# Loads issued inside the first pass, one pair's rows placed by two transfers, the biases turned by one product

## The chip, the core and the metric

The kernel runs on one core of a Trainium2 chip. The core has a matrix engine (PE), a vector engine (DVE), an activation engine (ACT), a general engine (POOL) and a queue engine (SP) that here only issues DMA transfers. Each engine works through its own instructions in order and waits on semaphores. The metric is the time on the device in microseconds (us), lower is better.

## The reference

```python
x = L0_attn_u                              # (16, 512, 128), float32
xn = _layernorm(x, axis=-1)
x = x + _L0_attn_ref(xn, ...) + _L0_ffn_ref(xn, ...)
...
# _L0_attn_ref: RMS norm, project to 64 states, a decaying sum over time, project back
u = _rmsnorm(u, norm_w)
h = dts[:, None] * a[:, None] ** t[None, :]
u_proj = jnp.einsum('bti,is->bst', u, Bmat)
x = conv(u_proj, flip(h))                  # causal, per state
y = jnp.einsum('bts,so->bto', x, C) + D
...
# _L0_ffn_ref: two layers of
h = shift_token(x); q, k, v = split(h @ wqkv)
q, k = rotary_xpos(l2norm(q) * qs, l2norm(k) * ksc)
x = x + local_attention(q, k, v) @ wo      # windows of 64, 8 heads of 64
h = shift_token(x)
h = (h - mu) / jnp.sqrt(var + 1e-05) * lg + lb
a, g = jnp.split(h @ w1 + b1, 2, axis=-1)
x = x + (a * jax.nn.gelu(g, approximate=False)) @ w2 + b2
```

## The kernel before

There are 16 sequences of 512 tokens, and two programs run one after the other, with a barrier between them.

`first_pass` handles the sequences in 8 pairs (`m`, with `g` 0 or 1 inside a pair). For each pair DVE takes statistics (`statistics`, `variances`), POOL turns them into scales and shifts (`inverse_deviations`, which ends with the `pow` for the RMS norm), ACT normalises (`normalise`), PE transposes (`turn_normalised`, L520), ACT copies the transposed rows to `xnT` (`copy_turned`, L471), and SP places them by DMA in `xT`, where the second program reads them (`place_xT`, L232 and L233). PE also projects (`project`, L529), DVE scales (`scale_drive`), PE transposes (`turn_drive`, L538), DVE scans over time (`scan`), PE projects back (`outputs`, L549), DVE adds to `u` (`add_sums`), and SP stores the sum (`store_sums`). `xnT` is a single buffer for the two sequences of a pair: the copy of pair m waits until the DMAs of pair m-1 have landed:

```python
wait(act, xT_in, 4 * 16 * m)
nc.scalar.copy(xnT[:, g], p_x[g][:, :]).then_inc(xnT_ready, 1)
```

The order on PE is a loop over steps n: `outputs(n-3)`, `turn_normalised(n-1, 0)`, `turn_drive(n-2)`, `turn_normalised(n-1, 1)`, `project(n-1, ·)`. On DVE a step is `statistics(n)`, `add_sums(n-3)`, `scale_drive(n-2)`, `variances(n)`, `scan(n-2)`. The distance from `outputs` of one pair to `outputs` of the next is called a step below.

Besides, the first pass prepares the weights: ACT rounds them, POOL or DVE takes the rest (`rest_of_wqkv`, `rest_of_wo`, `rest_of_w2`), and PE makes the bias of the hidden layer in `fold` (L563, L564), where for each of 12 blocks one product multiplies `w1_raw` by `ln_b` and a second one turns the row `b1_row` into a column. `fold` stands at the end of step 6. SP has issued all loads of `u` and of the weights before it issues the first `place_xT`.

`layer_steps` does the two layers in 32 steps, software-pipelined, with a hand-written order on each engine. ACT loads the table set for exp before its first step (L1026) and once in each step (L1021, after the gelu of the sequence two steps back).

Of the kernel before, what the change touches and what calls it, by code (L numbers as in the profile page):

```python
# [26 lines left out]
P = 128  # L27
NB = 16
SEQ = 512
# [5 lines left out]
WIN = 64  # L35
# [7 lines left out]
HB = 3  # L43
# [5 lines left out]
SETTINGS = 6  # L49
# [77 lines left out]
def first_pass(nc, ctx, i, u_tok, acc_tok, w):  # L127
# [18 lines left out]
    b1_row = sb("b1_row", [1, LAYERS * 2 * HID])  # L146
    one = sb("one", [1, 1])
# [56 lines left out]
    hidden += [(b1_row[:, :], i["b1"].rearrange("l (a h) -> a (l h)", a=1))]  # L204
# [17 lines left out]
    def _(sp):  # L222
# [3 lines left out]
        def place_xT(m, g):  # L226

            if not there(m):
                return
            at = (2 * m + g) * (SEQ + 1)  # L230
            wait(sp, xnT_ready, 2 * m + g + 1)
            sp.dma_start(w["xT"][0:WIN, at:at + SEQ], xnT[0:WIN, g]).then_inc(xT_in, 16)  # L232
            sp.dma_start(w["xT"][WIN:P, at + 1:at + 1 + SEQ], xnT[WIN:P, g]).then_inc(xT_in, 16)  # L233
# [17 lines left out]
        for b in range(6, 8):  # L251
            load(b)
        for dst, src in outs:
            sp.dma_start(dst, src).then_inc(out_in, 16)
        for b in range(8, 10):
            load(b)
        for dst, src in hidden:
            sp.dma_start(dst, src).then_inc(hidden_in, 16)
        for b in range(10, 12):
            load(b)  # L260
        for dst, src in last_in:
            sp.dma_start(dst, src).then_inc(late_in, 16)
        for b in range(12, NB):
            load(b)
        for n in range(PAIR_STEPS + 3):
            store_sums(n - 3)
            place_xT(n - 1, 0)
            place_xT(n - 1, 1)
        sp.wait_ge(xT_in, 4 * 16 * PAIR_STEPS)
# [3 lines left out]
    def _(pool):  # L273
# [48 lines left out]
        pool.memset(one[:, :], 1.0).then_inc(set_up, 1)  # L322
# [9 lines left out]
        inverse_deviations(5)  # L332
        rest_of_w2()
        inverse_deviations(6)
        inverse_deviations(7)
        rest_of_wqkv(1)
# [120 lines left out]
    def _(act):  # L457
# [9 lines left out]
        def copy_turned(m, g):  # L467
            act.wait_ge(xn_turned, 2 * m + g + 1)
            wait(act, projected, 2 * (m - 1) + g + 1)
            wait(act, xT_in, 4 * 16 * m)  # L470
            nc.scalar.copy(xnT[:, g], p_x[g][:, :]).then_inc(xnT_ready, 1)  # L471
# [24 lines left out]
        for m in range(PAIR_STEPS):  # L496
            for g in range(2):
                normalise(m, g)
            for g in range(2):
                copy_turned(m, g)  # L500
            if m == 2:
                round_wqkv(0)
            if m == 3:
                round_wo()
                round_w2()
            if m == 4:
                round_w1(0)
                round_w1(1)
            if m == 5:
                round_wqkv(1)  # L510

    @block.tensor
    def _(pe):
# [40 lines left out]
        def fold():  # L554

            pe.wait_ge(hidden_in, 16 * len(hidden))
            pe.wait_ge(set_up, SETTINGS)
            for l in range(LAYERS):
                for j in range(HB):
                    for a in range(2):  # L560
                        at = a * HID + HM * j
                        to = p_fold[0:HROWS[j], l, a, j:j + 1]
                        nc.tensor.matmul(to, w1_raw[:, l, at:at + HROWS[j]], ln_b[:, l:l + 1], start=True, stop=False)  # L563
                        last = nc.tensor.matmul(to, b1_row[:, 2 * HID * l + at:2 * HID * l + at + HROWS[j]], one[:, :],  # L564
                                                start=False, stop=True)
# [4 lines left out]
        for n in range(PAIR_STEPS + 3):  # L570
# [6 lines left out]
            if n == 6:  # L577
                fold()


def layer_steps(nc, ctx, acc_tok, out_tok, w):
# [277 lines left out]
    def _(act):  # L859
# [113 lines left out]
        def step(s, layer):  # L973
# [47 lines left out]
            act.preload_act_table_set(EXP_TABLES)  # L1021
# [4 lines left out]
        act.preload_act_table_set(EXP_TABLES)  # L1026
# [595 lines left out]
```

## Time and profile before

| | |
|---|---|
| median of 3 runs | 1402.01 us (1401.1 to 1404.5) |
| the profiled execution | 1404.44 us, span 1402.3 us |
| busy in the span | PE 93%, DVE 90%, POOL 77%, ACT 66% |
| first pass | 0 to 115.7 us |
| layer steps | 115.7 us to the end |

The span is the part of the execution that the profile's clock covers; 2.1 us lie around it. A busy share is a mean over both programs, and the matrix engine's 93% comes from the layer steps. The change touches almost only the first 115.7 us, so what is read below are stretches of it. In the timeline a row gives the start and the busy length of a group of instructions, and in square brackets how long the engine had been idle before it and what released it. A float32 product shows as two matmul records and two weight loads.

### The profile page before, as it was taken

How to read it: one execution, taken by the hardware profiler on the slowest of the kernel's cores; microseconds unless marked ns; L12 is line 12 of the kernel's file. 1: busy time of each engine (PE TensorE's matmuls, PEld its weight loads, DVE VectorE, ACT ScalarE, POOL GpSimd, SP SyncE). 2: the span in 40 equal slices, each digit the busy share in tenths (PEclk: the TensorE clock that was granted, in tenths of full speed). 3: DMA queues.
4: the chain of work that ended last, by engine and by line, in shares of the span. 5: the costliest groups of instructions: out<-in, count | busy, mean ns of one | idle time of the engine just before them, and what ended most of it. 6: DMA issues, size and time to landing. Idle time of an engine off the chain costs nothing.

```text
span 1402.3 us, 41596 instructions
## 1 busy us (share of the span) xinstructions
PE 1300.8 (93%) x14384; PEld 1065.4 (76%) x14384; DVE 1258.8 (90%) x2438; ACT 925.8 (66%) x1853; POOL 1076.1 (77%) x1236
## 2 busy tenths in 40 slices
PE   2695899999999999999999999999999999999974
PEld 2684688888888878888888888788888888878863
DVE  4535899999999999999999999999999999999972
ACT  2633577667677677777667766776766766767752
POOL 5533788888888888888888888888888888888861
PEclk9857999999999999999999999999999999999997
DMA  7432110101110111101011101111111111111100
GB/s 225 133 91 64 28 29 20 26 19 26 26 22 19 26 26 26 26 20 25 19 28 28 24 21 42 41 41 41 34 40 34 41 30 28 39 41 41 41 17 23
DMA packets 159937, 55.18 MB, mean 39 GB/s; under 512 B 122207, under 2 KB 157065, under 8 KB 159882
## 3 DMA queue, kind: packets, MB, share of 16 engines
q1 hardware_dynamic: 158970, 54.29, 16.1%
q8 instruction: 33, 0.54, 0.2%
q10 hardware_dynamic: 912, 0.17, 0.1%
q14 instruction: 22, 0.18, 0.0%
HBM read 12.49 MB, written 8.39 MB: 15 GB/s over the span
## 4 chain that ended last, share of the span: by engine, by line
PE 73%; DVE 10%; issue 6%; ACT 2%; POOL 1%; DVEq 1%; POOLq 0%; ACTq 0%
PE p_s L1299 7%; PE p_s L1289 6%; PE p_o L1310 4%; PE p_t L1316 4%; PE p_t L1251 4%; PE p_k L1310 4%; DVE rot L1038 3%; PE p_k L1260 3%; PE p_s L1281 2%; PE p_key L1229 2%; PE p_q L1316 2%; PE p_q L1229 2%; PE p_v L1230 2%; PE p_v L1229 2%; PE p_v L1231 2%
## 5 line engine op out<-in xcount | busy, mean ns | idle before, releaser
L787 POOL TENSOR_TENSOR qk_n<-rot 128x1024 f32<-128x1024 f32 x128 | 306.3, 2393 | 9.1 <-DVE rot L1038 8.6
L796 POOL TENSOR_TENSOR qk_n<-qk_n,rn 128x1024 f32<-128x1024 f32 x128 | 244.0, 1907 | 10.0
L804 POOL TENSOR_TENSOR oT_lo<-oT,oT_hi 128x512 fp32r<-128x512 f32 x128 | 164.8, 1289 | 10.6 <-ACT oT_hi L914 10.4
L1069 DVE TENSOR_REDUCE mx<-p_s 128x4 f32<-128x512 f32 x256 | 171.7, 681 | 0.5
L1076 DVE TENSOR_TENSOR below<-p_s,mx 128x512 f32<-128x512 f32 x256 | 169.1, 681 | 1.1
L899 ACT ACTIVATE probs<-p_s 128x512 f32<-128x512 f32 x256 | 145.9, 596 | 30.3 <-PE p_s L1299 23.7
L1038 DVE TENSOR_TENSOR rot<-p_q,turns 128x1024 f32<-128x1024 f32 x128 | 154.7, 1208 | 5.3 <-ACT sq L875 4.5
L1038 DVE TENSOR_TENSOR rot<-p_key,turns 128x1024 f32<-128x1024 f32 x128 | 155.4, 1214 | 1.4 <-POOL qk_n L787 1.3
L1048 DVE TENSOR_REDUCE ss<-sq 128x16 f32<-128x1024 f32 x128 | 155.0, 1211 | 1.0
L1299 PE MATMUL p_s<-ident,below 128*128 128x128 f32 x1024 | 149.2, 273 | 4.9 <-DVE below L1076 4.0
L907 ACT COPY oT<-p_t 128x512 f32<-128x512 f32 x128 | 74.4, 581 | 103.2 <-PE p_t L1316 103.2
L875 ACT ACTIVATE sq<-p_key 128x512 f32<-128x512 f32 x128 | 77.1, 602 | 98.7 <-PE p_key L1231 52.5
L1299 PEld LDWEIGHTS p_s<-ident,below 128*128 128x128 f32 x1024 | 122.7, 141 | 23.6 <-DVE below L1076 5.2
L1289 PE MATMUL p_s<-kT,qT 64*64 64x128 f32 x4096 | 134.0, 269 | 0.0
L875 ACT ACTIVATE sq<-p_q 128x512 f32<-128x512 f32 x128 | 76.7, 599 | 80.9 <-PE p_q L1231 77.6
L1289 PEld LDWEIGHTS p_s<-kT,qT 64*64 64x64 f32 x4096 | 121.2, 133 | 8.8
L1310 PEld LDWEIGHTS p_o<-v_mix,probs 128*64 128x64 f32 x1024 | 69.2, 137 | 39.6 <-issue 39.2
L830 POOL TENSOR_TENSOR g_lo<-gated,g_hi 114x512 fp32r<-114x512 f32 x64 | 82.5, 1289 | 17.3 <-ACT g_hi L971 17.3
L1063 DVE COPY qT<-p_t 128x512 f32<-128x512 f32 x128 | 88.5, 691 | 5.0 <-PE p_t L1251 3.1
L1310 PE MATMUL p_o<-v_mix,probs 128*64 128x65 f32 x1024 | 86.1, 227 | 4.1 <-issue 1.5
L1316 PE MATMUL p_t<-ident,o_tok 128*128 128x128 f32 x512 | 79.5, 278 | 9.0 <-DVE o_tok L1086 5.1
L1310 PE MATMUL p_o<-v_own,probs 128*64 128x65 f32 x1024 | 87.0, 228 | 0.0
(188 smaller groups left out, 3846.2 us busy)
## 6 DMA issues: line engine op xcount, KB each, us to landing
v_mix<-v_own SPq DMA_DIRECT2D x224, 128.0 KB, 2.7
u<-in_u SPq DMA_DIRECT2D x16, 256.0 KB, 5.3
xT<-xnT SPq DMA_DIRECT2D x32, 128.0 KB, 2.5
first_sums<-u SPq DMA_DIRECT2D x16, 256.0 KB, 2.6
acc<-first_sums SPq DMA_DIRECT2D x16, 256.0 KB, 3.2
out<-acc SPq DMA_DIRECT2D x16, 256.0 KB, 2.7
wqkv_raw<-in_wqkv SPq DMA_DIRECT2D x2, 768.0 KB, 8.9
w_raw<-in_w SPq DMA_DIRECT2D x2, 341.0 KB
```

The lines of the kernel that those rows point to most:

```text
L787: nc.gpsimd.tensor_tensor(qk_n[:, r % 2].rearrange("p a (h d) -> p a h d", h=2), rot[:, 0].rearrange("p a (h d) -> p a h d", h=2), rot_swa ...
L796: nc.gpsimd.tensor_tensor(qk_n[:, r % 2], qk_n[:, r % 2], rn[:, r % 2].unsqueeze(2).to_broadcast([P, 2 * HEADS, DH]), ALU.mult).then_inc(q ...
L804: nc.gpsimd.tensor_tensor(oT_lo[:, :, at], oT[:, r % 2], oT_hi[:, :, at].bitcast(F32), ALU.subtract).then_inc(o_lo_ready, 1)
L875: nc.scalar.activation(sq[:, HEADS * part:HEADS * (part + 1), :].rearrange("p h d -> p (h d)"), (p_q, p_key)[part][:, :], ACT.Square).then ...
L1038: nc.vector.tensor_tensor(rot[:, :, HEADS * part:HEADS * (part + 1), :], heads.unsqueeze(1).to_broadcast([P, 2, HEADS, DH]), w["turns"][:, ...
L1048: nc.vector.tensor_reduce(ss[:, :, 0], sq[:, :, :], AX.X, ALU.add).then_inc(ss_sum, 1)
L1069: nc.vector.tensor_reduce(mx[:, g, :], p_s[g][:, :, :], AX.X, ALU.max).then_inc(max_done[g], 1)
L1076: nc.vector.tensor_tensor(below[g][:, :, :], p_s[g][:, :, :], mx[:, g, :].unsqueeze(2).to_broadcast([P, PAIRS, P]), ALU.subtract).then_inc ...
L1289: last = nc.tensor.matmul(p_s[g][own, j, :], qT[rows, j, own], kT[rows, j, at:at + P], start=False, stop=True, skip_group_check=True)
L1299: last = nc.tensor.transpose(p_s[g][:, j, :], below[g][:, j, :], w["ident"][:, :])
L1310: last = nc.tensor.matmul(p_oh[g][own, j, :], probs[g][:, j, own], v[:, r, 2 * j + g, :], start=True, stop=True, skip_group_check=True)
L1316: last = nc.tensor.transpose(dst[:, P * c:P * (c + 1)], src(c), w["ident"][:, :])
```

## The change

SP no longer issues all loads ahead. It issues those of the first four pairs, of the rotary tables and of `wqkv`, and then in step n the placement of pair n-1, the loads of pair n+3, one group of weights (`wo` at n = 1, `w1` with the biases at n = 2, `w2` and the rest at n = 3), and the store of pair n-3. `place_xT` moves both sequences of a pair in two transfers of 64 partitions, where four of half the size stood, and waits for both copies. `b1` is loaded as 12 rows by six small transfers (one before), and one product with the identity turns them all; the 12 products with `ln_b` are added on top, and `fold` stands one step earlier. ACT rounds `w2` three pairs later, POOL takes the rest of `w2` last and the rest of `wqkv` of layer 1 ahead of the last `inverse_deviations`. The table set for exp is loaded at the end of ACT's first pass, and not in the first two layer steps.

```diff
@@ first_pass @@
-    b1_row = sb("b1_row", [1, LAYERS * 2 * HID])
-    one = sb("one", [1, 1])
+    b1_rows = sb("b1_rows", [LAYERS * 2 * HB, HM])
...
-    hidden += [(b1_row[:, :], i["b1"].rearrange("l (a h) -> a (l h)", a=1))]
+    b1_all = i["b1"].rearrange("l (a h) -> a (l h)", a=1)
+    for k in range(2 * LAYERS):
+        full = HB if k < 2 * LAYERS - 1 else HB - 1
+        hidden.append((b1_rows[HB * k:HB * k + full, :], b1_all[0, HID * k:HID * k + full * HM].rearrange("(j p) -> j p", p=HM)))
+    at = HID * 2 * LAYERS - HROWS[-1]
+    hidden += [(b1_rows[HB * 2 * LAYERS - 1:HB * 2 * LAYERS, 0:HROWS[-1]], b1_all[:, at:at + HROWS[-1]]),
+               (b1_rows[HB * 2 * LAYERS - 1:HB * 2 * LAYERS, HROWS[-1]:HM], b1_all[:, 0:HM - HROWS[-1]])]
@@ SP @@
-        def place_xT(m, g):
+        def place_xT(m):
...
-            at = (2 * m + g) * (SEQ + 1)
-            wait(sp, xnT_ready, 2 * m + g + 1)
-            sp.dma_start(w["xT"][0:WIN, at:at + SEQ], xnT[0:WIN, g]).then_inc(xT_in, 16)
-            sp.dma_start(w["xT"][WIN:P, at + 1:at + 1 + SEQ], xnT[WIN:P, g]).then_inc(xT_in, 16)
+            to = w["xT"][:, 2 * m * (SEQ + 1):2 * (m + 1) * (SEQ + 1)].rearrange("p (g c) -> p g c", g=2)
+            wait(sp, xnT_ready, 2 * m + 2)
+            sp.dma_start(to[0:WIN, :, 0:SEQ], xnT[0:WIN, :, :]).then_inc(xT_in, 16)
+            sp.dma_start(to[WIN:P, :, 1:SEQ + 1], xnT[WIN:P, :, :]).then_inc(xT_in, 16)
...
-        for b in range(6, 8):
-            load(b)
-        for dst, src in outs:
-            sp.dma_start(dst, src).then_inc(out_in, 16)
-        for b in range(8, 10):
-            load(b)
-        for dst, src in hidden:
-            sp.dma_start(dst, src).then_inc(hidden_in, 16)
-        for b in range(10, 12):
-            load(b)
-        for dst, src in last_in:
-            sp.dma_start(dst, src).then_inc(late_in, 16)
-        for b in range(12, NB):
-            load(b)
         for n in range(PAIR_STEPS + 3):
+            place_xT(n - 1)
+            if there(n + 3):
+                load(2 * n + 6)
+                load(2 * n + 7)
+            if n == 1:
+                for dst, src in outs:
+                    sp.dma_start(dst, src).then_inc(out_in, 16)
+            if n == 2:
+                for dst, src in hidden:
+                    sp.dma_start(dst, src).then_inc(hidden_in, 16)
+            if n == 3:
+                for dst, src in last_in:
+                    sp.dma_start(dst, src).then_inc(late_in, 16)
             store_sums(n - 3)
-            place_xT(n - 1, 0)
-            place_xT(n - 1, 1)
-        sp.wait_ge(xT_in, 4 * 16 * PAIR_STEPS)
+        sp.wait_ge(xT_in, 2 * 16 * PAIR_STEPS)
@@ POOL @@
-        pool.memset(one[:, :], 1.0).then_inc(set_up, 1)
...
         inverse_deviations(5)
+        inverse_deviations(6)
+        rest_of_wqkv(1)
+        inverse_deviations(7)
         rest_of_w2()
-        inverse_deviations(6)
-        inverse_deviations(7)
-        rest_of_wqkv(1)
@@ ACT @@
-            wait(act, xT_in, 4 * 16 * m)
+            wait(act, xT_in, 2 * 16 * m)
...
                 round_wo()
-                round_w2()
...
+            if m == 6:
+                round_w2()
+        act.preload_act_table_set(EXP_TABLES)
@@ PE, fold @@
-            pe.wait_ge(set_up, SETTINGS)
+            nc.tensor.matmul(p_fold[0:HM, :, :, :].rearrange("p l a j -> p (l a j)"), b1_rows[:, :],
+                             w["ident"][0:LAYERS * 2 * HB, 0:LAYERS * 2 * HB], start=True, stop=False, skip_group_check=True)
...
-                        to = p_fold[0:HROWS[j], l, a, j:j + 1]
-                        nc.tensor.matmul(to, w1_raw[:, l, at:at + HROWS[j]], ln_b[:, l:l + 1], start=True, stop=False)
-                        last = nc.tensor.matmul(to, b1_row[:, 2 * HID * l + at:2 * HID * l + at + HROWS[j]], one[:, :],
-                                                start=False, stop=True)
+                        last = nc.tensor.matmul(p_fold[0:HROWS[j], l, a, j:j + 1], w1_raw[:, l, at:at + HROWS[j]], ln_b[:, l:l + 1],
+                                                start=False, stop=True, skip_group_check=True)
...
-            if n == 6:
+            if n == 5:
                 fold()
@@ layer_steps, ACT @@
-            act.preload_act_table_set(EXP_TABLES)
+            if there(s - 2):
+                act.preload_act_table_set(EXP_TABLES)
...
-        act.preload_act_table_set(EXP_TABLES)
         act.wait_ge(zeroed, 6)
```

The instruction order of SP in the first pass, before. Each row is one transfer or a run of like ones (`x2`); `w_raw` is `w1` or `w2`.

```order
L224 DMA u<-in_u 128x4x128 x2
L254 DMA wo_raw<-in_wo 128x4x128 x2
L224 DMA u<-in_u 128x4x128 x2
L258 DMA w_raw<-in_w 128x682 x2
...
L224 DMA u<-in_u 128x4x128 x4
L232 DMA xT<-xnT 64x512 [waits xnT_ready]
L233 DMA xT<-xnT 64x512
L232 DMA xT<-xnT 64x512 [waits xnT_ready]
```

The same place now.

```order
L230 DMA u<-in_u 128x4x128 x2
L238 DMA xT<-xnT 64x2x512 [waits xnT_ready]
L239 DMA xT<-xnT 64x2x512
L230 DMA u<-in_u 128x4x128 x2
L264 DMA wo_raw<-in_wo 128x4x128 x2
L238 DMA xT<-xnT 64x2x512 [waits xnT_ready]
L239 DMA xT<-xnT 64x2x512
L230 DMA u<-in_u 128x4x128 x2
L267 DMA w_raw<-in_w 128x682 x2
```

The first placement has moved from behind 41 transfers to behind 16, and everything that follows a placement on SP now waits with it. The queue also shows this at step 3 of the new kernel, where eight small and middling transfers and two stores stand between two placements.

```order
L238 DMA xT<-xnT 64x2x512 [waits xnT_ready]
L239 DMA xT<-xnT 64x2x512
L230 DMA u<-in_u 128x4x128 x2
L270 DMA q_mask_raw<-in_q_mask 128x256
L270 DMA d_col<-in_D 128x1
L270 DMA b<-in_b 128x1
...
L247 DMA first_sums<-u 128x4x128 [waits acc_ready] x2
L238 DMA xT<-xnT 64x2x512 [waits xnT_ready]
L239 DMA xT<-xnT 64x2x512
```

On PE, the bias products, before (the first of twelve pairs of products) between the projections and the outputs of step 7:

```order
-L529 MATMUL p_proj<-b_mat,xnT 128x64 x8
-L563 MATMUL p_fold<-ln_b,w_raw 114x1
-L564 MATMUL p_fold<-one,b_row 114x1
-L563 MATMUL p_fold<-ln_b,w_raw 114x1
-L564 MATMUL p_fold<-one,b_row 114x1
```

and now, one step earlier:

```order
+L533 MATMUL p_proj<-b_mat,xnT 128x64 x8
+L561 MATMUL p_fold<-ident,b_rows 114x12
+L567 MATMUL p_fold<-ln_b,w_raw 114x1 x4
+L567 MATMUL p_fold<-ln_b,w_raw 113x1 x2
+L567 MATMUL p_fold<-ln_b,w_raw 114x1 x4
+L567 MATMUL p_fold<-ln_b,w_raw 113x1 x2
+L553 MATMUL p_y<-c_mat,states 128x128 x8
```

24 products have become 13.

## Rows read from the trace of the kernel before

**Rows 1.** Windows of PE: length, busy, matmul records, granted clock, DMA share, GB/s.
```profile
core 0: us, PE busy (x), PEclk, DMA share, GB/s
30.00:40.00 10.00, 0.00 (x0) 1.00 0.58 168
48.40:62.00 13.60, 9.55 (x89) 1.00 0.61 165
62.00:99.60 37.60, 35.66 (x180) 0.50 0.31 82
```

**Rows 2.** Timeline 17 to 42 us: start, length, engine, line, names, count, [idle before <-releaser].
```profile
17.08 0.59 ACT L471 COPY xnT<-p_x 128x512 f32<-128x512 f32 x1 [0.73 <-PE p_x L520]
...
23.20 0.50 SPq L262 DMA_DIRECT2D q_mask_raw<-in_q_mask  x1
...
23.68 3.19 ACT L463 ACTIVATE xn<-u,u_shift,rstd 128x128 f32<-128x128 f32 x8 [6.01 <-POOL u_shift L285]
...
27.14 1.06 PE L520 MATMUL p_x<-ident,xn 128*128 128x128 f32 x4
...
27.73 1.26 SPq L262 DMA_DIRECT2D w_raw<-in_w  x2
...
29.03 5.27 SPq L224 DMA_DIRECT2D u<-in_u  x4
...
31.28 0.25 POOL L285 TENSOR_SCALAR u_shift<-small 128x8 f32<-128x8 f32 x1
...
36.43 0.60 SPq L233 DMA_DIRECT2D xT<-xnT  x1
...
40.58 1.07 ACT L471 COPY xnT<-p_x 128x512 f32<-128x512 f32 x2 [13.71 <-DMA xT<-xnT]
...
41.21 3.67 PE L529 MATMUL p_proj<-b_mat,xnT 128*128 128x64 f32 x16 [13.01 <-ACT xnT L471]
```

**Rows 3.** Timeline of PE: L549, one row for each pair, pairs 0 to 6.
```profile
44.82 2.08 PE L549 MATMUL p_y<-c_mat,states 64*128 64x128 f32 x16
...
51.72 1.16 PE L549 MATMUL p_y<-c_mat,states 64*128 64x128 f32 x16
...
57.86 1.16 PE L549 MATMUL p_y<-c_mat,states 64*128 64x128 f32 x16
...
66.91 2.08 PE L549 MATMUL p_y<-c_mat,states 64*128 64x128 f32 x16
...
87.27 2.08 PE L549 MATMUL p_y<-c_mat,states 64*128 64x128 f32 x16
...
96.57 2.08 PE L549 MATMUL p_y<-c_mat,states 64*128 64x128 f32 x16
...
103.47 1.16 PE L549 MATMUL p_y<-c_mat,states 64*128 64x128 f32 x16
```

**Rows 4.** Timeline around `fold`: its first and last weight loads, and ACT after it.
```profile
75.97 0.51 PEld L563 LDWEIGHTS p_fold<-ln_b,w_raw 128*114 128x114 f32 x2
...
86.81 0.45 PEld L564 LDWEIGHTS p_fold<-one,b_row 1*113 1x113 f32 x2
...
90.43 0.59 ACT L471 COPY xnT<-p_x 128x512 f32<-128x512 f32 x1 [12.39 <-PE p_x L520]
```

**Rows 5.** Timeline of POOL: first and last instruction of one `inverse_deviations`, then `rest_of_wqkv(1)`.
```profile
91.96 0.24 POOL L278 TENSOR_SCALAR small<-mv 128x8 f32<-128x8 f32 x1 [15.09 <-DVE mv L392]
...
95.56 1.67 POOL L293 TENSOR_TENSOR rms<-small,exponent 128x8 f32<-128x8 f32 x1
...
97.20 3.44 POOL L315 TENSOR_TENSOR wqkv_lo<-wqkv_raw,wqkv_hi 128x1536 fp32r<-128x1536 f32 x1
```

**Rows 6.** Timeline of ACT and DVE where the layer steps begin.
```profile
115.66 1.28 ACT L1026 ACT_TABLE_LOAD   x1 [13.27 <-PEq L118]
...
116.86 0.07 DVE L1217 MEMSET ss<- 128x16 f32 x1
...
116.97 0.62 ACT L868 CAST h_hi<-xT 128x512 fp32r<-128x512 f32 x1
...
132.17 1.28 ACT L1021 ACT_TABLE_LOAD   x1
```

More of the change, by code:

```diff
@@ L48 @@
 STEPS = LAYERS * NB
-SETTINGS = 6
+SETTINGS = 5
 def rotary_tables():
```

## The prediction

> **What bounds the kernel now.** I read the slices of the span first, then the windows of the matrix engine, then the timeline of the first 130 us, since the change leaves the layer steps almost alone. The first pass ends at 115.7 us of a span of 1402.3 us. It has three costs of different kinds.
>
> The first is a stall. Between 30 and 40 us PE ran nothing at all [rows 1]. The timeline shows why. ACT had normalised pair 1 by 26.87 us (23.68 + 3.19) and PE had transposed it by 28.2 us (27.14 + 1.06), but ACT's copy to `xnT` began only at 40.58 us, after 13.71 us of waiting for the placement of pair 0 [rows 2]. The copies of pair 0 had been done at 17.67 us. SP issued nothing for them until it was through with all loads, the last four of which kept it from 29.03 to 34.3 us. The fourth placement transfer went out at 36.43 us, and the copy followed 3.5 us after its issue ended. The projections of pair 1 therefore began at 41.21 instead of some 28.2 us.
>
> The second is the pace of a step, start of L549 to start of L549 [rows 3]. It was 6.1 us (51.72 to 57.86) at the upper level of TensorE's clock and 9.3 us (87.27 to 96.57) at the lower. At the lower level PE is busy nearly without a gap, so PE is the bound; the same products take 1.16 us at the upper level and 2.08 us at the lower. The granted clock stands at 0.50 from 62 to 99.6 us [rows 1], though PE was busy for 35.66 of these 37.6 us. Before 48 us the column prints 1.00, but L549 at 44.82 us took its long duration, so PE ran at 1.2 GHz there too. Of the six steps between the rows, the first two and the last were short (6.9, 6.1, 6.9), the others were not (9.1, 20.4, 9.3).
>
> The third is `fold`, inside the step of 20.4 us. It runs from 75.97 to 87.26 us, 11.3 us for 48 weight loads, 0.235 each, and it hides behind nothing: ACT, which had normalised the next pair long before, idled 12.39 us [rows 4].
>
> **The change part by part.**
>
> The order of SP and the placement. The first placement now waits only for the copies of pair 0 (17.67 us). I expect two issues of about 0.6 us and a landing some 3 us on, near 22 us. The copy of pair 1 is wanted at 26.9 us, so it no longer waits. PE can go on at 28.2 us instead of 41.21: **minus 13.0 us**. What is late next is the shift of pair 2, which POOL gives at 31.53 us [rows 2]; its normalised tiles come at 33.2 us, just as PE, which has projections (3.5 us) and outputs (2.1 us) to do from 28.2 on, ends these at 33.8 us. So the shift costs nothing, and 13.0 stands. From below: if that landing took as long as the whole queue needed, a repeat of the end of rows 2, 1 or 2 us come back. I take none.
>
> Every step's loads are now behind a placement. The loads of pair 6 go out with n = 3, three steps before DVE wants them, which is 18 us at the short pace; four loads needed 5.27 us just to be issued against a full queue. They stay hidden. The tighter place is the placement of pair 3, which stands behind two loads, the eight transfers that took SP from 23.20 to 28.99 us, and two stores, all behind the placement of pair 2 (about 38 us). That is some 8 us of issuing, hence 46 to 47 us, where a short step wants it at about 44 and a long one at 48. The cost is 0 to 2 us; I take **plus 0.3**. A transfer of twice the size adds a little to its landing, in the shadow of the 3.2 us in which ACT normalises.
>
> `fold`. 24 products become 13, each with two weight loads. L563 on 128 rows and L564 on one row cost the same [rows 4], so I price the identity product, with 12 columns instead of one, like the others: 26 loads at 0.235 are 6.1 us at the lower level, 5.2 saved; scaled by 1.16 to 2.08 they are 3.4 us at the upper level, 7.9 saved. `fold` now follows the outputs of pair 2, where the clock was still up before, at the end of step 5, so either may hold. I take the middle, **minus 6.6 us**. The extra five small transfers for the rows of `b1` are issued 20 us before `fold` wants them.
>
> The clock. The same products stand in the same order, so I expect as many short steps as before, three of six, and count 0. This is the widest unknown: each step that changes level moves the time by 3.2 us. The bounds are minus 9.6 us with no long step and plus 9.6 us with no short one.
>
> POOL's rest of `wqkv` ahead of the last `inverse_deviations`. One such block runs from 91.96 to 97.23 us, 5.3 us, and the subtraction takes 3.44 [rows 5], 8.7 together. In a long step (9.3) it hides; in a short one (6.1) the shift of pair 7 comes 2.6 us late, and with it ACT, PE and all that follow. 0 to 2.6, and I take **plus 0.6**. The work on `w2` that moves the other way (ACT after pair 3, POOL after pair 5) had slack before, so it gives back nothing; it ends up behind the last block, in the shadow of three steps.
>
> The table loads. The one at 115.66 us ends at 116.94, but DVE's fills end at 116.93 too and ACT waits for them, so its removal frees only some hundredths [rows 6]. Its new place, behind the last copy, is in idle time. The one at 132.17 us stands ahead of a logarithm in step 0, and the second like it in step 1; the rotations of DVE set the pace there. 0 to 2.6 us (twice 1.28), and I take **minus 0.3**, nearer the zero of the first.
>
> The sum: minus 13.0, plus 0.3, minus 6.6, 0, plus 0.6, minus 0.3, is minus 19.0 us. From the profiled 1404.4 us that gives 1385.4. The median of the runs lay 2.4 us below the profiled time, and I carry that over: **1383 us**.
>
> A rule that bears on the clock stands in the Trainium skill, page "TensorE: Matmul & The Clock Gate", section "Part 1: The HAM clock gate": the lower level is the default, and sustained activity of PE releases it. By that rule the removal of the one long idle stretch would leave PE at the upper level for the whole first pass. Rows 1 speak only half for it: the clock did rise after a busy stretch at 48 us, but it stayed down over a later one that was 95% busy.
>
> **The rivals.** *The clock stays up.* With the stall gone PE works from 25 us on nearly without a gap, and nothing lowers the clock. Then three more steps are short (minus 9.6) and `fold` costs 3.4 us (another minus 1.3): about 30 us gained, 1372 us. For it: the clock rose at 48 us straight after projections, outputs and transposes in a row, and the same row now comes at 28 us. Against it: 62 to 99.6 us. The Trainium skill's page named above speaks for this rival.
>
> *The clock stays down.* All six steps long and `fold` at 6.1 us: plus 9.6 and plus 1.4, about 8 us gained, 1394 us. For it: `fold`, with its one-column products, now stands in the middle of the pass.
>
> *The order on SP gives a new wait.* If placements sit behind loads in the queue in each of steps 2 to 5, copies are late by up to 2 us each, 8 us in all, and 1391 us remain. For it: the issue of four loads took 5.27 us when the queue was full. Against it: by 40 us the transfers have spare room (share 0.58) [rows 1].
>
> *Slower than before.* The loads of `u`, bound to the placements, come so late that DVE's statistics wait in every step. It takes over 19 us of waiting to get there. That needs each of the four late pairs to be 5 us late, so landings of over 20 us after their issue. Nothing in rows 2 is near it.
>
> *No change at all* would need a gain that the barrier between the programs swallows. SP's last store follows the last `add_sums` in both kernels, so the end of the first pass moves with it.
>
> **How the numbers follow.** The forecast, with three short steps give or take one, 0.72 (1377 to 1389). Clock up 0.08, clock down 0.09, new wait on SP 0.07, slower 0.02, no change 0.02. A measurement of this kernel can tell about 0.3%, 4.2 us, from no change. All cases but the last two are faster by more than that: 0.96 faster, 0.02 within, 0.02 slower. The range takes in one case's neighbours on each side, 1375 to 1391, and leaves out the ends at 1372 and 1394.
>
> **What would show it.** The copy of pair 1 should begin near 27 us with PE as its releaser, and the first L549 row near 32 us instead of 44.82. `fold` should be 26 weight loads in 3 to 6 us. No row of DVE's statistics should wait for a load. The shift of pair 7 should be late only where the clock is up. The barrier should fall at 96 to 97 us, and the layer steps should take what they took, within 1 us. I am wrong if a long wait of ACT for a placement stays, or if the clock differs in more than one step of six.

## The result, and the profile after

| | before | after |
|---|---|---|
| median | 1402.82 us (1399.36 to 1407.89, 6 runs) | 1394.04 us (1388.9 to 1399.8, 6 runs) |
| ratio after to before, 95% interval | | 0.9933 [0.9911, 0.9954] |
| the profiled execution | 1404.44 us, span 1402.3 | 1394.42 us, span 1392.5 |
| first pass ends | 115.66 us | 105.70 us |
| the rest of the span | 1286.6 us | 1286.8 us |

The kernel became faster, by 8.8 us where 19 were forecast, and the time lies 3 us above the end of the range. The whole difference is in the first pass. PE's rows of `outputs` (now L553) show it by steps, beside [rows 3]. The columns are start, length, engine, line, names and count.

```profile
33.01 1.16 PE L553 MATMUL p_y<-c_mat,states 64*128 64x128 f32 x16
...
39.80 1.16 PE L553 MATMUL p_y<-c_mat,states 64*128 64x128 f32 x16
...
48.23 2.08 PE L553 MATMUL p_y<-c_mat,states 64*128 64x128 f32 x16
...
68.03 2.08 PE L553 MATMUL p_y<-c_mat,states 64*128 64x128 f32 x16
...
77.32 2.08 PE L553 MATMUL p_y<-c_mat,states 64*128 64x128 f32 x16
...
86.62 2.08 PE L553 MATMUL p_y<-c_mat,states 64*128 64x128 f32 x16
...
93.52 1.16 PE L553 MATMUL p_y<-c_mat,states 64*128 64x128 f32 x16
```

The first row stands 11.8 us earlier. But the six steps are 6.8, 8.4, 19.8, 9.3, 9.3 and 6.9 us, 60.5 in all, where they were 6.9, 6.1, 9.1, 20.4, 9.3 and 6.9, 58.7 in all, although `fold` lies in them with half of its old length. So the stall went, `fold` shrank, and some 8 us came back inside the steps: 2.3 in the second step (8.4 where 6.1 stood) and 5.5 in the third (14.6 without `fold`, where 9.1 stood). The waits of the stretch say where (engine and line, whom it waited for, us in all, times, longest).

```profile
PE p_x L524 <- ACT xn L465: 25.3, 6, 16.6
...
ACT xnT L473 <- DMA xT<-xnT: 9.7, 2, 8.4
```

Before, ACT waited once for a placement, 13.7 us. Now it waits twice, 1.24 us for that of pair 2 and 8.43 us for that of pair 3, and PE stood still behind these waits for 0.95 and 4.94 us. The timeline of SP around the second:

```profile
44.67 0.75 SPq L270 DMA_DIRECT2D w_raw<-in_w  x2
45.46 1.86 SPq L270 DMA_DIRECT2D b<-in_b  x1
47.36 1.22 SPq L270 DMA_DIRECT2D w_raw<-in_w  x2
48.63 3.54 SPq L247 DMA_DIRECT2D first_sums<-u  x2
52.22 0.78 SPq L238 DMA_DIRECT2D xT<-xnT  x1
53.04 0.62 SPq L239 DMA_DIRECT2D xT<-xnT  x1
```

and of the engines that wait for it:

```profile
53.24 1.06 PE L524 MATMUL p_x<-ident,xn 128*128 128x128 f32 x4
...
58.60 1.07 ACT L473 COPY xnT<-p_x 128x512 f32<-128x512 f32 x2 [8.43 <-DMA xT<-xnT]
...
59.24 3.67 PE L533 MATMUL p_proj<-b_mat,xnT 128*128 128x64 f32 x16 [4.94 <-ACT xnT L473]
62.84 0.55 PE L561 MATMUL p_fold<-ident,b_rows 12*114 12x12 f32 x2
63.32 4.77 PE L567 MATMUL p_fold<-ln_b,w_raw 128*114 128x1 f32 x24
68.03 2.08 PE L553 MATMUL p_y<-c_mat,states 64*128 64x128 f32 x16
```

The placement of pair 3 was expected on the queue at 46 to 47 us. It went out at 52.22: one one-column load alone (`b<-in_b`, which is `b2`) held SP for 1.86 us and the two stores held it for 3.54. Its data landed 5 us later, and the copy followed at 58.60.

A slow issue could mean that the DMA engines are full. They were not. The DMA view of 44 to 54 us has 40 slices of 0.25 us: the busy share of the 16 DMA engines in tenths, what they moved, and below it the issues with the size of each.

```profile
DMA  9999999622442100122244310000000499999999
GB/s 356 330 344 340 346 281 235 78 34 88 115 127 84 43 27 21 23 48 52 49 123 152 98 35 18 14 23 18 18 18 20 129 295 281 274 301 287 293 316 231
...
first_sums<-u SPq DMA_DIRECT2D x2, 256.0 KB, 5.2
...
w_raw<-in_w SPq DMA_DIRECT2D x2, 114.0 KB
w_raw<-in_w SPq DMA_DIRECT2D x2, 56.5 KB
```

From 50 to 51.75 us they moved 14 to 23 GB/s, mostly 18, at a share under a tenth, while SP could not issue. With all engines at work the same view shows about 290 GB/s, and 290 / 16 is 18: the rate is that of one DMA engine of sixteen, with the queue standing behind it. This state, a queue of transfers held by a few engines, is called a jam below; the expectations call it a plug. The four loads named `w_raw` at L270 are those of `w2`: two of 114 rows by two blocks (114 KB) and two of 113 rows (56.5 KB, or 57.9 in thousands of bytes). At 18 GB/s the two of 113 rows alone take 2 x 57.9 / 18 = 6.4 us, about the length of the low stretch, 46 to 51.75 us. This is the rule of the Trainium skill, page "DMA: Bandwidth & Descriptors", section "Why a DMA increments its semaphore by 16 and not by 1": a transfer issued from SP runs on as many engines, up to 16, as divide the sizes of the outermost dimensions. By it 114 rows go to 6 engines and 113 rows to one. The traces agree: 18 GB/s for one engine here, and in the trace of before (shown with e11) four slices of 109 to 114 GB/s, six times as much. The experiments e9 and e11 test it by the number of rows alone.

### The profile page after: what moved, and what is told of

It reads as the page before. It is cut to its first block, busy times and chain, and to the rows that moved or that the text cites. A ratio compares the mean times of both kernels' runs of the same rounds, so it can differ in the third digit from the quotient of the medians.

```text
span 1392.5 us, 41537 instructions
## 1 busy us (share of the span) xinstructions
PE 1295.2 (93%) x14362; PEld 1060.1 (76%) x14362; DVE 1261.1 (91%) x2438; ACT 923.3 (66%) x1851; POOL 1076.3 (77%) x1235
## 4 chain that ended last, share of the span: by engine, by line
PE 73%; DVE 10%; issue 6%; ACT 2%; POOL 1%; DVEq 1%; POOLq 0%; ACTq 0%
PE p_s L1302 7%; PE p_s L1292 6%; PE p_o L1313 4%; PE p_t L1319 4%; PE p_t L1254 4%; PE p_k L1313 4%; DVE rot L1041 3%; PE p_k L1263 3%; PE p_s L1284 2%; PE p_key L1232 2%; PE p_q L1319 2%; PE p_q L1232 2%; PE p_v L1233 2%; PE p_v L1232 2%; PE p_key L1234 2%
## 5 line engine op out<-in xcount | busy, mean ns | idle before, releaser
L833 POOL TENSOR_TENSOR g_lo<-gated,g_hi 114x512 fp32r<-114x512 f32 x64 | 82.4, 1287 | 17.3 <-ACT g_hi L974 17.3
```

## The experiments

Two theories of the missing time stood against each other at first. **Queue**: SP is stuck behind the last group of loads at step 3, and with it the placement of pair 3 (within it: behind the one-column loads, behind the four loads of `w2`, or behind transfers of twice the size). **Clock or start**: the pass lost it to a late start (below) or to TensorE's lower level. Every ratio is to the kernel before on the same chip. Beside it stand the gain in us and two readings of the profile: ACT's waits for `xT`, and the step of PE (L553 to the next) that holds `fold`.

| run | ratio, interval | gain | waits for xT | step with fold |
|---|---|---|---|---|
| after | 0.9933 [0.9911, 0.9954] | 8.8 | 9.7 | 19.8 |
| e1 after again, one execution | | 6.3 | 4.8 | 18.6 |
| e14 after, timed again | 0.9908 [0.9880, 0.9935] | 13.3 | 9.7 | 19.6 |
| e3 one-column loads at n = 0 | 0.9918 [0.9893, 0.9942] | 9.2 | 5.0 | 18.8 |
| e4 four placements a pair | 0.9901 [0.9881, 0.9922] | 12.0 | 12.2 | 21.6 |
| e2 last group at n = 0 | 0.9859 [0.9829, 0.9888] | 18.1 | 3.1 | 11.6 |
| e9 `w2` split at 112 rows | 0.9868 [0.9849, 0.9888] | 17.3 | 4.8 | 9.7 |
| e13 both | 0.9861 [0.9832, 0.9889] | 20.2 | 1.3 | 9.7 |
| e10 e9, POOL's rest of `wqkv` last | 0.9884 [0.9856, 0.9912] | 13.8 | 4.2 | 16.0 |
| e12 e10 with four placements | 0.9891 [0.9872, 0.9910] | 14.7 | 0.0 | 11.6 |
| e7 e2, POOL's tables last | 0.9904 [0.9879, 0.9928] | 15.0 | 3.3 | 9.4 |
| e8 e7 with four placements | 0.9905 [0.9876, 0.9933] | 15.5 | 3.8 | 9.7 |
| e5 before, new `fold` alone | 0.9972 [0.9953, 0.9991] | 3.8 | 12.6 | 11.5 |
| e6 after, old `fold` | 0.9965 [0.9944, 0.9987] | 7.1 | 8.2 | 15.7 |
| e11 before, `w2` split alone | 0.9971 [0.9957, 0.9986] | 3.4 | 7.8 | 15.8 |

The gain is the difference of the medians. One kernel's executions differ by 5 us and more on either side of their median, so gains that differ by less than 4 us are not told apart below.

### The wait again, and the last group moved (e1, e2)

e1 is the changed kernel, unaltered.

> The changed kernel, unaltered, profiled once more. Theory Q (the queue): the wait of ACT for the placement of pair 3 is built into the order of SP's queue, so it is there again, 7 to 9 us long, and the interval between the outputs of pairs 2 and 3 is again 18 to 20 us. Theory L (luck): the wait was an accident of one execution; then it is under 2 us and the time near 1388 us. The slow start of pair 0 (its normalisation at 14.85 us instead of 12.70) is expected by neither; if it hangs on the moment at which a load lands it may be gone.

It took 1397.63 us. The stores on SP again took 3.56 us (from 49.88), ACT waited 4.76 us until 59.83, where 7 to 9 were expected, and the step with `fold` took 18.6. The wait is no accident of one execution, though its length varies.

```diff
-            if n == 3:
+            if n == 0:
                 for dst, src in last_in:
                     sp.dma_start(dst, src).then_inc(late_in, 16)
```

> The eight transfers last_in (mask, D, b2, w2) are issued at n = 0, ahead of the first placement, where SP has nothing to do for some 8 us. Theory Q: the placement of pair 3 is no longer stuck, ACT's wait of 8.4 us falls under 2 us, PE gets back the 4.9 us it idled, and some more if the clock stays up: 4 to 8 us faster than the changed kernel, 1386 to 1390 us. Rival D (the load as a whole): the DMA engines had too much to move between 41 and 60 us, whatever was in the group; then moving 0.47 MB ahead saves at most 2 us. Rival C (clock): the wait only filled time that a lower clock would have taken; then the time stays within 2 us of the changed kernel.

It took 1385.89 us (1380.26 to 1391.52). The stores of pair 0 are issued in 1.05 us, no wait for a placement is over 1.64 us, and the first pass ends at 100.45. The jam has not gone: on SP it now stands at 17.95 to 24.5 us (one load of `b2` held it 2.48 us, the first placement 2.72), and the DMA share from 22 to 24 us is 0.21. At that place only one copy waits for it, 1.48 us. So the queue theory holds. The start is no part of it: in e2 the first outputs stand at 35.16 us, later than in after. How much of the gain came by way of the clock, this run does not say.

### Which of the transfers (e3, e4, e9, e11)

e3 takes only the one-column loads out of the group.

```diff
+            if n == 0:
+                for dst, src in last_in:
+                    if dst.shape[-1] == 1:
+                        sp.dma_start(dst, src).then_inc(late_in, 16)
             if n == 3:
                 for dst, src in last_in:
-                    sp.dma_start(dst, src).then_inc(late_in, 16)
+                    if dst.shape[-1] != 1:
+                        sp.dma_start(dst, src).then_inc(late_in, 16)
```

> Of last_in only the three loads of one column (D and twice b2, 128 pieces of 4 bytes each) are issued at n = 0; mask and w2 stay at n = 3. Theory Q1: the one-column loads are what plugs the queue while the DMA engines stand at a share of 0.12 to 0.28; then this does nearly all that moving the whole group does, 4 to 7 us. Theory Q2: it is w2 and the order as such; then ACT's wait stays above 5 us and the time within 2 us of the changed kernel.

1394.77 us (1389.09 to 1396.99), as after, and ACT's wait was 4.98 us. The four loads of `w2` now held SP themselves, 4.58 us from 42.59, and the stores another 3.77. One-column loads show the jam in the trace, since they stand behind it, but they do not make it.

e4 puts the four transfers of half the size back in the changed kernel.

```diff
-            place_xT(n - 1)
+            place_xT(n - 1, 0)
+            place_xT(n - 1, 1)
```

> A pair's rows placed by four transfers again, the first two behind the first copy; all else as in the changed kernel. If two large transfers behind the second copy are part of the trouble, ACT's waits (1.2 and 8.4 us) shrink by 1 to 2 us each and the time by 2 to 3. If Theory Q holds alone, the long wait stays, the four issues (0.5 to 0.6 us each) even add about 1 us to it, and the time is within 1.5 us of the changed kernel, rather above.

1391.96 us (1388.98 to 1393.68). A placement lands in 2.4 us instead of 4.2 (medians), yet the long wait is still there, 8.74 us, and the time is not told apart from that of after. The size of the transfers is not the cause either.

e9 leaves every transfer at its place and only cuts those of `w2` so that 112 rows go by themselves.

```diff
-                    (w2_raw[0:HROWS[-1], l, HB - 1], i["w2"][l, (HB - 1) * HM:HID, :])]
+                    (w2_raw[0:112, l, HB - 1], i["w2"][l, (HB - 1) * HM:(HB - 1) * HM + 112, :]),
+                    (w2_raw[112:HROWS[-1], l, HB - 1], i["w2"][l, (HB - 1) * HM + 112:HID, :])]
```

and the same for the blocks of 114 rows.

> The changed kernel, with each load of w2 split into one of 112 rows and one of the rest (2 rows or 1), all still at n = 3. e3_columns_at_0 has shown that the one-column loads are not the plug: with them gone the share of the DMA engines still fell to 0.09 between 48 and 50 us and SP was stuck 3.8 us at the first store. Theory R: what plugs the queue is the loads of 114 and of 113 rows, whose pieces go to few of the 16 DMA engines (a share of 0.12 is two of 16); in 112 rows, 16 times 7, they spread. Then the share no longer falls below 0.3 while SP is stuck, the store of pair 0 is issued in about 1 to 2.3 us, ACT's wait for the placement of pair 3 falls from 5 to 8 us under 2 us, and the time is 5 to 9 us under the changed kernel, like e2_last_at_0 or better (1383 to 1389 us against 1404 of before). Rival S: four more transfers only lengthen the queue; same or 1 us slower than the changed kernel.

1386.27 us (1384.13 to 1389.1), with four more transfers to issue. The same stretch of SP, and the DMA view of 44 to 54 us:

```profile
44.36 1.49 SPq L272 DMA_DIRECT2D w_raw<-in_w  x4
45.89 0.35 SPq L272 DMA_DIRECT2D b<-in_b  x1
46.28 1.49 SPq L272 DMA_DIRECT2D w_raw<-in_w  x4
47.81 0.96 SPq L249 DMA_DIRECT2D first_sums<-u  x2
48.82 0.60 SPq L240 DMA_DIRECT2D xT<-xnT  x1
```

```profile
DMA  9999999957311377251899999999998799989999
...
w_raw<-in_w SPq DMA_DIRECT2D x2, 112.0 KB
w_raw<-in_w SPq DMA_DIRECT2D x2, 56.0 KB
```

The issue of each of these loads takes under 0.4 us, the stores take 0.96 us instead of 3.54, and the placement goes out 3.4 us earlier. The longest run of slices under 100 GB/s is 0.75 us, where it was 2.25; that is less than was expected, since the share still fell to 0.1 there. ACT's longest wait fell from 8.43 to 3.07 us, not under 2 as expected. PE's rows show no idle time for it any more:

```profile
54.70 1.97 PE L535 MATMUL p_proj<-b_mat,xnT 128*128 128x64 f32 x16
56.59 0.36 PE L563 MATMUL p_fold<-ident,b_rows 12*114 12x12 f32 x2
56.89 2.55 PE L569 MATMUL p_fold<-ln_b,w_raw 128*114 128x1 f32 x24
59.37 1.86 PE L555 MATMUL p_y<-c_mat,states 64*128 64x128 f32 x16
```

The step is 10 us shorter than in after though only 4.94 us of idle time went. The windows say where the other half came from (length, busy, records, granted clock, DMA share, GB/s). First after, then e9.

```profile
46.00:52.00 6.00, 5.36 (x31) 0.50 0.22 57
52.00:58.00 6.00, 1.97 (x8) 0.50 1.03 258
58.00:62.00 4.00, 2.76 (x13) 0.50 0.74 193
```

```profile
46.00:52.00 6.00, 5.94 (x34) 0.50 0.74 186
52.00:58.00 6.00, 5.03 (x41) 0.93 1.00 252
58.00:62.00 4.00, 4.00 (x35) 0.71 0.78 207
```

In after PE was busy for 1.97 of the 6 us from 52 and stayed at 1.2 GHz; in e9 it was busy for 5.03 of them, the granted clock was 0.93, and `fold` and the projections ran at the short durations. The wait thus cost its own length and, in this execution, the upper level of the clock over the work behind it. The other profiles agree. In all five with the jam ahead of it (after, e1, e3, e4, e14) the new `fold` took 5.2 us, the lower level. Of the seven without (e2, e7, e8, e9, e10, e12, e13) it took 5.2 only in e10, where PE had idled too (below), and 2.8 to 3.6 in the others. This is read from profiles, one for each run; no run changes the clock by itself.

e11 makes the same cut in the kernel before, where all loads stand ahead of the first placement.

> The kernel before with w2 loaded in rows of 112 and the rest, nothing else. By theory R the same plug stands in the kernel before, between 26 and 33 us (share 0.30, 0.25, 0.11), where it keeps the last four loads of u and then the first placement back. Without it the first placement goes out some 5 to 7 us sooner, and the time is 4 to 7 us shorter than before. By rival S nothing moves (within 1.5 us).

1400.25 us (1395.46 to 1404.92), ratio 0.9971 [0.9957, 0.9986]. The last four loads of `u`, 5.27 us of issuing in [rows 2], took this:

```profile
27.50 2.04 SPq L226 DMA_DIRECT2D u<-in_u  x4
29.58 0.55 SPq L234 DMA_DIRECT2D xT<-xnT  x1
```

The first placement goes out at 29.58 instead of 34.35 us, and ACT's wait falls from 13.71 to 7.76 us. Both this and the gain of 3.4 us lie a little under what was expected. So the jam was in the kernel before as well and made part of its stall. There the share had been 0.11 to 0.30 from 26 to 32 us. Its row of `b2`, and its DMA view of 24 to 34 us:

```profile
25.48 2.20 SPq L262 DMA_DIRECT2D b<-in_b  x1
```

```profile
DMA  9999997544443100011113443000000001899777
GB/s 318 265 279 326 320 328 135 114 109 111 111 131 94 45 25 23 20 21 19 23 37 102 125 133 84 18 14 20 20 18 18 20 18 55 266 262 279 221 184 223
```

The low stretch comes in two waves, one for each layer of `w2`: first some 110 GB/s, then some 18 to 23, as 6 engines and then one would give.

### Both cures, and after beside them (e13, e14)

e13 has the edits of e2 and e9 together; e14 is the changed kernel again. They ran on the same chip.

> Both cures at once: the loads of w2 split into 112 rows and the rest, and the whole last group issued at n = 0. If the wait on SP is the queue behind the w2 loads and nothing else (theory R), each cure alone already removes it, so the two together give about what each gave alone, 1384 to 1388 us, and less than 9 us under the changed kernel beyond that. If the waits of ACT of 4.8 us that remained with the split alone also came on the path, another 2 to 4 us go: 1382 to 1384 us.

> The changed kernel as it is, timed beside the double cure on the same chip. If the 8 to 9 us between them are real and not the spread of the executions, its ratio stays near 0.993 (1393 to 1395 us), with the interval above that of the other run. If it was the spread, the two intervals overlap.

e13 took 1385.27 us (1382.44 to 1388.45), e14 1392.17 (1388.53 to 1395.21). No execution of the one reaches into those of the other, and the medians are 6.9 us apart. The two intervals of the ratios to before overlap by a hair (0.9880 to 0.9889), and e14 came out at 0.9908, not at 0.993. So the difference is real on this chip, but its size is known to some us only. Together the cures give no more than each alone that could be told apart.

### The fold alone (e5, e6)

e5 is the kernel before with the new products and small loads of `b1`, at the old place; e6 is the changed kernel with the old ones, at n = 6. The core of the edit, as e5 has it:

```diff
+        nc.tensor.matmul(p_fold[0:HM, :, :, :].rearrange("p l a j -> p (l a j)"), b1_rows[:, :], ...
...
-                        nc.tensor.matmul(to, w1_raw[:, l, at:at + HROWS[j]], ln_b[:, l:l + 1], start=True, stop=False)
-                        last = nc.tensor.matmul(to, b1_row[:, ...], one[:, :], start=False, stop=True)
+                        last = nc.tensor.matmul(to, w1_raw[:, l, at:at + HROWS[j]], ln_b[:, l:l + 1], start=False, stop=True)
```

> The kernel before, with nothing changed but the biases: 12 rows loaded by six transfers, one product with the identity, 13 products, still at the end of step 6. By the trace of before fold hides behind nothing, so 26 weight loads instead of 48, 5.2 us at the lower level of the clock to 7.9 at the upper, should come off: 5 to 8 us faster than before. The rival says that the shorter fold only lets the next step wait for something else (POOL, ACT); then less than 2 us.

> The changed kernel with the old fold (24 products, the row b1_row, end of step 6). If the parts add up, it is 5 to 6 us slower than the changed kernel, so only about 3 to 5 us faster than before. If the wait for the placement of pair 3 hides part of fold in the changed kernel, the two are closer than 3 us.

e5 took 1400.28 us (1395.01 to 1405.89), 3.9 us by the ratio, between 1.3 and 6.6. Its `fold` ran at the upper level in 2.95 us (80.11 to 83.06). e6 took 1397.04 us (1395.5 to 1405.82), by the ratios 4.5 and 8 us behind the two timings of after; its `fold` took 9.0 us (65.92 to 74.87). The forecast of the prediction was 6.6, from 5.2 at the lower level and 7.9 at the upper; e5 alone was expected to gain 5 to 8 us, and its median lies below that. In the profile of after 62.84 to 68.03 us are 5.2 us at the lower level, 0.2 a load, against 11.3 before: 6.1 saved. The timings are too wide to say whether all of it reaches the end.

### POOL's order (e7, e8, e10, e12)

The start of the changed kernel lost time where POOL's tables and DVE's constants meet (last section), and the rest of `wqkv` on POOL was a term of the sum. e7 is e2 with `scale_tables` moved to the end of POOL, e8 adds the four placements.

```diff
-        scale_tables(0)
         inverse_deviations(1)
-        scale_tables(1)
...
         rest_of_w2()
+        scale_tables(0)
+        scale_tables(1)
```

> As e2_last_at_0 (the group last_in at n = 0), and POOL makes the rotary tables (scale_tables) last, not between the first blocks of inverse_deviations. Theory P: three of DVE's column operations stood against POOL's table work at 12.75 to 15.4 us and pair 0 began 2.1 us late by that, and the shift of pair 2 comes 2.7 us late behind the second table; then 2 to 4 us faster than e2_last_at_0. Rival: the late start comes from the landing of the first loads alone; then pair 0 still starts at 14 us or later and the time is the same within 1 us.

> As e7_turns_late, with four placements for a pair instead of two. e4_four_places was about 3 us faster against before than the changed kernel. If the waits of ACT for placements (1.5 us each in e2_last_at_0) hang on the second copy and the double size, this is 1 to 3 us faster than e7_turns_late and the best of all, 1378 to 1382 us. If not, the same within 1 us.

1389.09 us (1383.59 to 1394.1) and 1388.63 (1386.78 to 1397.98): 2 to 4 us over e2 were expected from the first, and there was no gain. The start did come earlier, with ACT's first normalisation at 13.81 us, but in e7 the jam stands at the start too, and the copy of pair 1 waited 2.70 us for the placement of pair 0. In e7 the mechanism of the POOL term can be seen, since two short steps stand together there:

```profile
67.04 3.44 POOL L318 TENSOR_TENSOR wqkv_lo<-wqkv_raw,wqkv_hi 128x1536 fp32r<-128x1536 f32 x1
70.55 0.25 POOL L281 TENSOR_SCALAR small<-mv 128x8 f32<-128x8 f32 x1
...
72.97 0.25 POOL L288 TENSOR_SCALAR u_shift<-small 128x8 f32<-128x8 f32 x1
73.26 3.21 ACT L465 ACTIVATE xn<-u,u_shift,rstd 128x128 f32<-128x128 f32 x8 [1.84 <-POOL u_shift L288]
```

ACT waits 1.84 us and the step grows from 6.0 to 8.1 us, 2.1 where 2.6 was the bound. In after the same subtraction (77.95 to 81.39) lies in a step of 9.3 us, and POOL is idle for 0.62 us behind it: no cost. e10 and e12 take the subtraction behind the last block of POOL, on top of e9.

```diff
-        rest_of_wqkv(1)
         inverse_deviations(7)
+        rest_of_wqkv(1)
```

> As e9_w2_in_112, and POOL takes the rest of wqkv of layer 1 behind the last inverse_deviations again. In e7_turns_late, at the upper level of the clock, the subtraction held up the shift of pair 7 and the step took 8.1 us instead of 6.1. Where that step is long it costs nothing. I expect 0 to 2 us faster than e9_w2_in_112, most likely not to be told from it.

> As e10_112_pool_last, with four placements for a pair. e4_four_places came out some 3 us better against before than the changed kernel did, though its two intervals overlap. With the queue free the first two placements need not wait for the second copy, and the landings of 2.4 instead of 4.1 us should matter only in short steps: 0 to 3 us faster than e10_112_pool_last, 1380 to 1385 us.

1389.79 us (1380.83 to 1394.49) and 1388.87 (1386.53 to 1393.03), no faster than e9, and e12 outside its forecast of 1380 to 1385. The order of POOL gave nothing that these runs can show.

The profile of e10 shows something else. Its loads of `w2` are cut and SP is not held up (the stores take 0.96 us, the placement of pair 3 goes out at 49.91), and yet ACT waited 3.33 us for that placement. PE was at the upper level, had done its step's work early, and stood still:

```profile
55.71 3.67 PE L535 MATMUL p_proj<-b_mat,xnT 128*128 128x64 f32 x16 [2.97 <-ACT xnT L475]
```

In e9 the wait of 3.07 us cost nothing, as PE was at the lower level and busy. So without the jam the order on SP can still make this placement late by some 3 us where the step is short. It is one profile; e12, with four placements for a pair, shows no such wait.

## Why the prediction was wrong, step by step

**Right.** The stall went as described. The copy of pair 1 began at 29.36 us (27 forecast) with no wait for a DMA, the outputs of pair 0 came 11.8 us earlier (13.0 forecast). No statistics waited for a late load. The subtraction on POOL hid. The layer steps took 1286.8 us against 1286.6. The term of 0.3 for the table loads can't be tested by that: in the profiles of the kernels that share the new layer steps they took from 1284.4 to 1288.9 us. Of the six steps two were short (6.8 and 6.9 us) where three were expected, and one of 8.4 lay between.

**Wrong: the term for the queue of SP, plus 0.3 with a bound of 2.** Its size by the runs is some 7 us: e13 against e14 on one chip gives 6.9. By the gains of e2 and e9 it is 9.3 and 8.5 against the first timing of after, but 4.8 and 4.0 against the second, so 4 to 9 is what can be said. Of the idle time of PE, 5.9 us stood behind the two waits for placements in after, and 1.2 in e9.

The prediction's working counted issue times: two loads, the eight transfers that took 23.20 to 28.99 us in [rows 2], and two stores, "some 8 us of issuing" between the placements. For a queue that takes transfers as they come the count is right: in e9 it took 8.1 us (40.75 to 48.82), with four transfers more. In after it took 10.6 (41.60 to 52.22). What it missed is that the rows that it counted from were themselves a jam. A load of `w2` took 0.38 us to issue, but `b` in the middle of them took 2.20, and the loads of `u` behind them stretched to 5.27, and that was laid to a queue full of large loads. It was the queue behind the 113-row and 114-row loads, which needs its time wherever they stand. In the old order it ran out in a stall that was counted already; in the new one it was carried to 46 to 52 us, where the next placement stood behind it and nothing covered it. The window that was weighed against the rival of a new wait gave a share of 0.58 [rows 1], and was read as "spare room". It is a mean over 0.11 (30 to 32 us) and 0.70 (34 to 40). A low share while SP can't issue is here no spare room but the mark of few engines at work. The sign that the prediction named for its being wrong, a long wait of ACT for a placement that stays, is the one that came.

The rival *The order on SP gives a new wait* is the one that came about, at 1391 us with a chance of 0.07. Its form was off: not four copies late by 2 us each but one by 8.4 and one by 1.2. The measured 1394 is also the figure of the rival *The clock stays down*, by coincidence: two of the six steps were short, and the idle time of PE has no place in that rival.

**The size of the rest.** With the wait cured the time comes near the sum: 0.9865 forecast (1385.4 of 1404.4), 0.9859, 0.9868 and 0.9861 measured in e2, e9 and e13, but 0.9884 and 0.9891 in e10 and e12, which have the same cure. That the first three agree so closely is in part luck, as the terms were off both ways. Of the first term, 13.0, part was lost to a late start: the projections of pair 1 began at 30.59 us, not at 28.2, and won back half of the delay by running at the upper level. `fold` was sized a little too long at either level (5.2 us where 6.1 stood, 2.8 in e9 where 3.4 stood), and its saving of 6.1 in the profile is near the 6.6 of the sum. The 0 for the clock is not refuted by any run, and none shows it either: the profiles of the one kernel, after, e1 and e14, have two, two and three short steps of six.

**The clock rule.** The clock neither stayed up nor down for the whole pass in any of the profiles, so neither of the two rivals of the clock came about. In after it was up from the outputs of pair 0 and fell at about 45 us, after four microseconds (42 to 46) of which PE was busy for 2.38, with the idle 0.95 us behind the first of the two waits among them. Busy time did not bring it back soon: from 60 to 68 us PE was busy without a gap at 1.2 GHz, and the granted clock rose again only at about 90 us. So the rule that the prediction weighed for the first rival did not come out here.

**The range** was too narrow at the top. It took 2 us as the bound for the queue, and the trace of before held the price: six microseconds of low share, 26 to 32 us, under an SP that was busy issuing.

## What to carry to other kernels

Before moving transfers, look for stretches where the queue's issues are long and the DMA share is low: that is a jam of few engines, and it travels with the transfers that make it. Cut such loads to a number of rows that divides by 16 and a small rest; here that gave 4 to 9 us in the changed kernel and 3.4 in the one before. And when a stall is removed, ask what else ran out inside it.

## What the runs showed of the hardware

**Rows of a transfer.** Four loads of 113 and 114 rows, in pieces of 512 bytes, held the queue of SP for some 6 us, at 109 to 114 GB/s and then down to 18. With 112 rows in a load of their own the same bytes held it no longer. Transfers behind them waited to be issued, though they had nothing to do with them. The runs cut both row counts at once; that the 113 rows are the worse ones is read from the rate.

**A small operation beside POOL.** In after DVE's constants ran into POOL's tables:

```profile
12.75 1.26 POOL L302 TENSOR_TENSOR turns<-rot_raw,scales 128x512 f32<-128x512 f32 x1
...
12.95 1.08 DVE L357 TENSOR_TENSOR col<-col,dt_a 128x1 f32<-128x1 f32 x1
13.97 1.42 POOL L305 TENSOR_TENSOR turns<-rot_raw,scales 128x256 f32<-128x256 f32 x2
14.06 0.65 DVE L358 TENSOR_TENSOR col<-col 128x1 f32<-128x1 f32 x1
```

Two operations on one column took 1.08 and 0.65 us. Before they took 0.16 each, done ahead of POOL's table. Each ends as one of POOL's does. ACT's first normalisation began at 14.85 us instead of 12.70, which is where the first term lost. Of these 2.1 us some 0.7 are not POOL's: DVE's first operation after the landing of `norm_w` began at 12.14 us instead of 11.40. The Trainium skill, page "SBUF — State Buffer", section "SBUF: two separate sides", says that an operation of DVE with two inputs in SBUF and one of GpSimd (POOL here) that reads SBUF exclude each other on a shared pair of ports, and that the loser waits for the whole instruction; the rows agree. It hangs on some tenths: in the seven profiles where DVE began this work at 12.0 us or later, one or both operations took 0.64 to 1.21 us, and in the seven where it began by 11.8 both took 0.16. In e7 and e8, which move POOL's tables to the end, it began at 12.5 and 12.9, and both took 0.16.

**One execution is a weak witness of the clock.** Executions of one kernel differ by 5 us and more, and their profiles by a step or two at the other level: of the eight rows of L553 three were short in after (1.16 us), four in e14 and two in e1, which are one kernel. A step at the other level is 3.2 us more or less, so a cause worth less than that has to be read from medians of several executions.
